# The zeros of the second table in the second edge stage, with 56 pairs gathered ahead

## The chip, the core and the metric

The kernel runs on one core of a Trainium2 chip. The metric is the device time of one execution in microseconds (us), the median of several runs. The engines are TensorE (PE), VectorE (DVE), ScalarE (ACT), GpSimd (POOL) and SyncE (SP); SyncE issues most of the DMAs, GpSimd the indirect ones (gathers and scatters).

## What is computed

Two graph layers over 100000 nodes (160 features: 64 scalars, 32 vectors of 3) and 25000 edges, each followed by a residual sum and a layer norm:

```python
def reference(x, src, dst, edge_attr_3, edge_attr_4, edge_attr_64, edge_attr_8, node_vec1, ...):
    edge_index = jnp.stack([src, dst])
    x = _layernorm(x + _L0_gnn_ref(x, edge_attr_3, edge_attr_64, ..., edge_index), axis=-1)
    x = _layernorm(x + _L1_gnn_ref(x, node_vec1, edge_attr_4, edge_attr_8, ..., src, dst), axis=-1)
    return x

# a layer, in short
w = act(edge_feature @ fc1) @ fc2              # weights of each edge
xs, xv = node rows of one end of the edge      # gather
tp = products of w, xs, xv and the edge's direction
agg = segment_sum(tp, other end, num_segments=100000)   # scatter with addition
out = f(agg @ W_out, x @ W_skip)               # per node
```

## The kernel before

Edges are taken in 98 pairs of tiles (`PAIRS`, 2 x 128 edges each) and 49 quads (`QUADS`, two pairs); nodes in 196 groups of 512. The program has four stages, one after the other: edge stage 0, node stage 0, edge stage 1, node stage 1. An edge stage ends, for TensorE and SyncE, with the wait for `L.scattered`, which counts the landed scatters; only then are the sums read by the node stage.

A table of sums in HBM belongs to each layer: `sums0` (101376 rows of 192 words) and `sums1` (101376 rows of 161 words). A table has to be zeroed before the first scatter adds to it. `zero_part` issues one write of zeros from an SBUF tile: 2 x 128 rows of `ZERO_W[k]` words. Before, `ZERO_W` is (2376, 483), which makes 32 writes of 2376 KB for `sums0` and 132 of 483 KB for `sums1`.

An edge stage, engine by engine:

- SyncE (`sync_edges`, L343 the zeros, L353 the hidden rows, L358 the key rows) loops over the pairs. For a pair it loads two blocks of hidden rows, at most 7 pairs ahead of TensorE; for every second pair the key rows of a quad (256 KB), 4 quads ahead. In stage 0, from pair 1 on, it issues one write of zeros of `sums0` for each pair, with at most three in flight (it waits for the third write back). From pair 32 on (`FIRST_ZERO1`) it issues two writes of zeros of `sums1` for each pair, without a wait.
- GpSimd (`pool_edges`) gathers the node rows of a pair with two indirect DMAs (L442), at most 7 pairs in flight and 40 pairs ahead of TensorE, and adds a quad's sums to the table with four (L455), after those of the quad before have landed. Its order is: gather up to `gathers_ahead + gathers_per_quad * q` pairs, then scatter quad q. Layer 0 has 56 ahead and one pair for each quad, layer 1 has 8 ahead and two pairs for each quad. The first scatter also waits for all zeros of its table. In layer 0 every seventh gather carries a power of 14 columns (L434).
- TensorE, ScalarE and VectorE compute the messages of a pair and the sums of a quad. ScalarE copies a quad's sums into one of 17 slots (`ACC_SLOTS`), which come free when a quad's scatters have landed. The matmuls of L647 are one group of ten instructions for each pair.

Of the kernel before, what the change touches and what calls it, by code (L numbers as in the profile page):

```python
# [40 lines left out]


QUADS = PAIRS // 2
ZERO_W = (2376, 483)
ZERO_DMAS = (TABLE * OUT0 // P // (2 * ZERO_W[0]), TABLE * OUT1 // P // (2 * ZERO_W[1]))
FIRST_ZERO1 = 32
HID_SLOTS, KEY_SLOTS, GATHERS = 7, 4, 7
GOT_SLOTS, ACC_SLOTS = 40, 17
NORM_PAIRS = 7
# [9 lines left out]
class Turn:  # L59
# [8 lines left out]
    @property  # L68
    def n(self):
        return self.unroll * self.i + self.offset  # L70
# [41 lines left out]
def build_gnn(nc, t_in, out):  # L112
# [11 lines left out]
    with ctx:  # L124
        def sb(name, shape, dt=fp32):
            return ctx.enter_context(nc.sbuf_tensor(name, shape, dt))
# [4 lines left out]
        def sem(name):  # L131
            return ctx.enter_context(nc.semaphore(name))

        def ring(name, n):
            return [sem(f"{name}_{k}") for k in range(n)]
# [38 lines left out]
        s_zero_tile = sem("zero_tile_ready")  # L174
        s_first = sem("first_loads")
        ZERO_SLOTS = 3
        s_zeroed = [ring("sums0_zeroed", ZERO_SLOTS), [sem("sums1_zeroed")]]
        s_constants = sem("constants_ready")
        s_spare = sem("spare_ready")
        s_zeros = sem("zeros_ready")  # L180
# [5 lines left out]
        arena = sb("arena", [P, GOT_SLOTS * 2 * ROW + ACC_SLOTS * 4 * OUT0])  # L186
        zeros = sb("zeros", [P, ZERO_W[0]])
        edge_hid = [[sb("hid%d_%d" % (k, b), [P, TILE]) for b in range(HID_SLOTS)] for k in range(2)]
# [18 lines left out]
        def edge_layer(k):  # L207
            L = Layer(k)
            L.w = 224 if k == 0 else 192
            L.xv = 160 if k == 0 else V3  # L210
            L.x = S + L.xv
            L.blocks = [(0, 128), (128, 128)] + ([(256, 96)] if k == 0 else [])
            L.out = OUT0 if k == 0 else OUT1
            L.sa_w = 128 if k == 0 else V + OUT1
            L.vo = 96 if k == 0 else 1 + S
            L.hidden_dram = t_in["hidden_in_%d" % k]
            L.gather_key = cols_i["dst_cols" if k == 0 else "src_cols"]
            L.key_i = cols_i["src_cols" if k == 0 else "dst_cols"]
            L.key_rows = t_in["src_rows" if k == 0 else "dst_rows"]
            L.rows = t_in["x_rows"] if k == 0 else x1_rows  # L220
            L.sums = sums0 if k == 0 else sums1
            L.gathers_ahead = 56 if k == 0 else 8
            L.gathers_per_quad = 1 if k == 0 else 2
            n = lambda x: "%s_%d" % (x, k)
            L.hid = edge_hid[k]
            L.got = [arena[:, b * 2 * ROW:(b + 1) * 2 * ROW].rearrange("p (a w) -> p a w", a=2) for b in range(GOT_SLOTS)]
            at = GOT_SLOTS * 2 * ROW
            L.acc = [arena[:, at + b * 4 * OUT0:at + b * 4 * OUT0 + 4 * L.out].rearrange("p (a w) -> p a w", a=4) for b in range(ACC_SLOTS)]
            L.wx = [t[:, :, 0:L.w + L.x] for t in edge_wx]
            L.prod = edge_prod  # L230
            L.t0, L.t1, L.t2 = edge_t
            L.dot, L.cross = edge_dot, edge_cross
            L.pT = edge_pT
            L.msg = [t[:, 0:4 * L.out].rearrange("p (a w) -> p a w", a=4) for t in edge_msg]
            L.outer = sb(n("outer"), [P, 2, L.out])
            L.key = sb(n("key"), [P, 2 * PAIRS])
            L.away = sb(n("away"), [P, 2 * PAIRS])
            L.sidx = sb(n("sidx"), [P, 2 * PAIRS], i32)
            L.scattered, L.features_up, L.lhs_ready = sem(n("scattered")), sem(n("features_up")), sem(n("lhs_ready"))
            L.wx_done, L.x_ready, L.products_ready = sem(n("wx_done")), sem(n("x_ready")), sem(n("products_ready"))  # L240
            L.pt_done, L.pt_ready, L.m_done = sem(n("pt_done")), sem(n("pt_ready")), sem(n("m_done"))
            L.msg_ready, L.same_ready, L.sidx_ready = sem(n("msg_ready")), sem(n("same_ready")), sem(n("sidx_ready"))
            L.c_done, L.acc_ready = sem(n("c_done")), sem(n("acc_ready"))
            L.before_ready, L.move_ready = sem(n("before_ready")), sem(n("move_ready"))
            L.t0_ready, L.dot_ready, L.outer_ready = sem(n("t0_ready")), sem(n("dot_ready")), sem(n("outer_ready"))
            if k == 0:
                L.cross_parts, L.cross_ready = sem(n("cross_parts")), sem(n("cross_ready"))
            else:
                L.geo_ready = sem(n("geo_ready"))
            return L  # L250

        def filled(k, total, slots, n):

            return k * len(range(n % slots, total, slots)) + n // slots + 1

        layers = [edge_layer(0), edge_layer(1)]


# [80 lines left out]
        def zero_part(engine, k, i):  # L339

            w = ZERO_W[k]
            parts = (sums0, sums1)[k].rearrange("r w -> (r w)").rearrange("(n p a w) -> n p a w", p=P, a=2, w=w)
            engine.dma_start(parts[i], zeros[:, 0:w].unsqueeze(1).to_broadcast((P, 2, w))).then_inc(s_zeroed[k][i % len(s_zeroed[k])], 16)  # L343

        def sync_edges(sp, L):
            h = HIDDEN[L.k]
            zero0 = zero1 = 0
            for n in range(PAIRS):
                b = n % HID_SLOTS
                if n >= HID_SLOTS:  # L350
                    sp.wait_ge(L.features_up, n - HID_SLOTS + 1)
                for a in range(2):
                    sp.dma_start(L.hid[b][a * h:(a + 1) * h, :], L.hidden_dram[:, (2 * n + a) * TILE:(2 * n + a + 1) * TILE]).then_inc(hidden_loaded[b], 16)  # L353
                if n % 2 == 0:
                    q = n // 2
                    if q >= KEY_SLOTS:
                        sp.wait_ge(L.same_ready, q - KEY_SLOTS + 1)
                    sp.dma_start(edge_krow[q % KEY_SLOTS][:, :].rearrange("p (a w) -> p a w", a=2),  # L358
                                 L.key_rows[n:n + 2, :].unsqueeze(0).to_broadcast((P, 2, 2 * TILE))).then_inc(krow_loaded[q % KEY_SLOTS], 16)
                if L.k == 0 and n >= 1:  # L360
                    while zero0 < min(n, ZERO_DMAS[0]):
                        if zero0 == 0:
                            sp.wait_ge(s_zero_tile, 1)
                        if zero0 >= ZERO_SLOTS:
                            sp.wait_ge(s_zeroed[0][zero0 % ZERO_SLOTS], 16 * (zero0 // ZERO_SLOTS))
                        zero_part(sp, 0, zero0)
                        zero0 += 1
                if L.k == 0 and n >= FIRST_ZERO1:
                    while zero1 < min(2 * (n - FIRST_ZERO1 + 1), ZERO_DMAS[1]):
                        zero_part(sp, 1, zero1)  # L370
                        zero1 += 1

        def sync_nodes(sp, L):
            lead = 8 if L.k == 0 else 14
# [29 lines left out]
        @block.sync  # L404
        def _(sp):
            sp.dma_start(vec[:, :, :].rearrange("p t c -> p (t c)"), t_in["edge_vec"]).then_inc(s_first, 16)
            for n in cols_i:
                sp.dma_start(cols_i[n][:, :], t_in[n]).then_inc(s_first, 16)
            for n in ("in_v_0", "out_sa_0", "out_dc_0", "out_b_0"):
                sp.dma_start(wt[n][:, :], t_in[n]).then_inc(s_setup, 16)  # L410
            for a in range(2):
                sp.dma_start(wt["fc2_in_s_0"][a * S:(a + 1) * S, :], t_in["fc2_in_s_0"][(1 - a) * S:(2 - a) * S, :]).then_inc(s_setup, 16)
            sp.wait_ge(s_skip_zero, 1)
            for a in range(2):
                sp.dma_start(fc1[0][a * S:(a + 1) * S, a, S:2 * S], t_in["fc1_0"]).then_inc(s_setup, 16)
            sync_edges(sp, layers[0])
            sp.wait_ge(layers[0].scattered, 64 * QUADS)
            sync_nodes(sp, nodes[0])
            sync_edges(sp, layers[1])
            sp.wait_ge(layers[1].scattered, 64 * QUADS)  # L420
            sync_nodes(sp, nodes[1])
            wait_stored(sp, nodes[1])
# [755 lines left out]
```

## Time and profile before

| | us |
|---|---|
| median of 3 runs | 2825.99 (2822.41 to 2826.76) |
| the profiled execution | 2838.76 |
| its span | 2837.0 |
| TensorE busy in the span | 2450.5 (86%) |
| GpSimd busy in the span | 2118.2 (75%) |
| VectorE busy in the span | 2080.1 (73%) |
| ScalarE busy in the span | 1785.9 (63%) |

By the first reads of the tables and the first gathers of the second layer, edge stage 0 lasts to 848.9, node stage 0 to about 1536, edge stage 1 to 2190.6, and node stage 1 to the end. Shares of the whole span mix these four stages; each has to be read by itself. In the rows below the times are from the start of the span, a line number is that of the kernel, and what stands behind an arrow is what ended the idle time.

### The profile page before, as it was taken

How to read it: one execution, taken by the hardware profiler on the slowest of the kernel's cores; microseconds unless marked ns; L12 is line 12 of the kernel's file. 1: busy time of each engine (PE TensorE's matmuls, PEld its weight loads, DVE VectorE, ACT ScalarE, POOL GpSimd, SP SyncE). 2: the span in 40 equal slices, each digit the busy share in tenths (PEclk: the TensorE clock that was granted, in tenths of full speed). 3: DMA queues.
4: the chain of work that ended last, by engine and by line, in shares of the span. 5: the costliest groups of instructions: out<-in, count | busy, mean ns of one | idle time of the engine just before them, and what ended most of it. 6: DMA issues, size and time to landing. Idle time of an engine off the chain costs nothing.

```text
span 2837.0 us, 65541 instructions
## 1 busy us (share of the span) xinstructions
PE 2450.5 (86%) x18244; PEld 2331.4 (82%) x18244; DVE 2080.1 (73%) x9067; ACT 1785.9 (63%) x4087; POOL 2118.2 (75%) x2139
## 2 busy tenths in 40 slices
PE   6999999766629999999997988888886799999997
PEld 5888999756629999999996988888885788888886
DVE  5767788534416787888786776666664799999998
ACT  3444555322208899999896444444442699999998
POOL 7842677777866676777676688888886688899888
PEclk9999999877869999999998999999998899999999
DMA  9999999877549899999894445454544899999994
GB/s 361 412 414 318 262 230 234 177 147 148 84 46 329 298 314 303 300 319 307 301 315 161 70 73 76 72 75 73 75 73 71 309 318 317 316 315 316 317 317 174
DMA packets 324751, 648.07 MB, mean 228 GB/s; under 512 B 41264, under 2 KB 146736, under 8 KB 316336
## 3 DMA queue, kind: packets, MB, share of 16 engines
q1 hardware_dynamic: 248144, 576.92, 60.8%
q0 software_dynamic: 75264, 67.79, 17.1%
q8 instruction: 81, 1.33, 0.2%
q14 instruction: 142, 1.16, 0.1%
q10 hardware_dynamic: 1120, 0.88, 0.1%
HBM read 338.00 MB, written 307.42 MB: 228 GB/s over the span
## 4 chain that ended last, share of the span: by engine, by line
PE 56%; issue 17%; DMA 9%; POOL 7%; DVE 6%; ACT 4%; SPq 1%; POOLq 1%; DVEq 0%; ACTq 0%
PE wide L647 8%; PE wide L624 6%; PE wide L722 6%; PE wide L721 5%; DMA sums<-zeros 5%; PE wide L719 4%; PE wide L671 4%; PE wide L668 4%; PE wide L657 3%; ACT arena L838 3%; PE wide L634 3%; PE wide L625 3%; PE wide L706 3%; PE wide L707 3%; DVE wide L1057 2%
## 5 line engine op out<-in xcount | busy, mean ns | idle before, releaser
L455 POOL DMA_INDIRECT sums<-arena,sidx x392 | 644.9, 1645 | 282.7 <-issue 188.1
L838 ACT ACTIVATE arena<-arena,node_shift,node_rstd 128x160 f32<-128x160 f32 x1568 | 684.5, 510 | 13.2 <-POOL node_shift L581 10.5
L721 PE MATMUL wide<-w_skip_s,same 128*128 128x96 f32 (+1 forms) x3136 | 586.3, 269 | 60.1 <-DVE arena L1068 59.9
L722 PE MATMUL wide<-w_skip_v,same 128*128 128x96 f32 x3136 | 631.3, 283 | 0.0
L721 PEld LDWEIGHTS wide<-w_skip_s,same 128*128 128x128 f32 x3136 | 498.3, 192 | 99.8 <-issue 99.3
L473 POOL TENSOR_TENSOR node_rstd<-node_varp,minus_half 128x4 f32<-128x4 f32 x392 | 398.0, 1015 | 210.3 <-DVE node_varp L1042 158.2
L722 PEld LDWEIGHTS wide<-w_skip_v,same 128*128 128x128 f32 x3136 | 480.1, 193 | 0.0
L823 ACT ACTIVATE same<-wide 128x1024 f32<-128x1024 f32 x392 | 393.3, 1004 | 89.2 <-PE wide L707 89.2
L755 ACT ACTIVATE wx<-wide 128x896 f32<-128x896 f32 (+1 forms) x196 | 164.4, 839 | 401.8 <-PE wide L625 401.8
L985 DVE BATCH_NORM_STATS2 node_stats<-arena 128x6 f32<-128x160 f32 x1568 | 392.0, 315 | 0.1
L706 PE MATMUL wide<-ident,arena 128*128 128x128 f32 x1568 | 365.9, 274 | 1.8 <-DMA arena<-sums 1.8
L707 PE MATMUL wide<-ident,arena 128*128 128x128 f32 x1568 | 365.7, 274 | 0.0
L647 PE MATMUL wide<-msg,same 128*128 128x192 f32 (+1 forms) x1960 | 326.7, 313 | 3.1 <-DVE msg L969 2.0
L657 PE MATMUL wide<-hid,w_fc 128*128 128x128 f32 x784 | 135.5, 299 | 215.7 <-issue 154.4
L488 POOL TENSOR_TENSOR arena<-arena 128x640 f32<-128x640 f32 x196 | 281.0, 1433 | 50.8 <-DVE arena L1008 34.5
L657 PEld LDWEIGHTS wide<-hid,w_fc 128*128 128x128 f32 x784 | 115.0, 204 | 233.7 <-issue 215.2
L647 PEld LDWEIGHTS wide<-msg,same 128*128 128x128 f32 x1960 | 294.2, 190 | 4.2 <-DVE msg L969 2.6
L1057 DVE SCALAR_TENSOR_TENSOR wide<-wide,by_cos,arena 128x160 f32<-128x160 f32 x784 | 243.8, 383 | 57.8 <-POOL by_cos L552 54.5
L624 PE MATMUL wide<-w_fc_in_s,hsT 128*128 128x288 f32 (+1 forms) x784 | 264.4, 420 | 4.5 <-ACT xvT L783 4.5
L442 POOL DMA_INDIRECT arena<-in_x_rows,dst_cols x196 | 210.0, 1072 | 57.9 <-issue 57.4
L575 POOL TENSOR_TENSOR arena<-arena,by_sin 128x640 f32<-128x640 f32 x196 | 245.5, 1253 | 5.2
L442 POOL DMA_INDIRECT arena<-x_rows,src_cols x196 | 196.9, 1004 | 65.2 <-issue 57.3
(112 smaller groups left out, 5324.8 us busy)
## 6 DMA issues: line engine op xcount, KB each, us to landing
sums<-zeros SPq DMA_DIRECT2D x32, 2376.0 KB, 22.3
arena<-sums SPq DMA_DIRECT2D x196, 384.0 KB, 5.1
sums<-zeros SPq DMA_DIRECT2D x132, 483.0 KB
arena<-in_x_rows SPq DMA_DIRECT2D x196, 322.0 KB, 4.2
x_rows<-arena SPq DMA_DIRECT2D x196, 322.0 KB, 3.9
arena<-x_rows SPq DMA_DIRECT2D x196, 322.0 KB, 3.8
arena<-sums SPq DMA_DIRECT2D x196, 322.0 KB, 4.9
out_rows<-arena SPq DMA_DIRECT2D x196, 320.0 KB, 3.5
```

The costliest lines, as they stand in the source:

```text
L442: gp.indirect_dma_start(L.got[b][:, a, :], None, L.rows, bass.IndirectOffsetOnAxis(ap=L.gather_key[:, 2 * n + a:2 * n + a + 1], axis=0)).t ...
L455: gp.indirect_dma_start(L.sums, bass.IndirectOffsetOnAxis(ap=L.sidx[:, 4 * q + tile:4 * q + tile + 1], axis=0), L.acc[q % ACC_SLOTS][:, po ...
L473: nc.gpsimd.tensor_tensor(node_rstd[b][:, :], node_varp[b][:, :], minus_half[:, 0:J], ALU.pow).then_inc(L.rstd_ready, 1)
L624: mm(pWX[:, a, 0:end], edge_hsT[t % 2][:, a * TILE:(a + 1) * TILE], fc2_in_s[:, :], start=True, stop=True)
L647: last = mm(C[:, pos, :], same[:, at:at + TILE], msg[:, a, :], start=a == tile, stop=a == 3)
L706: nc.tensor.transpose(xt[:, j * P:(j + 1) * P], x[:, j, 0:P], ident[:, :])
L707: last = nc.tensor.transpose(xt[:, (J + j) * P:(J + j + 1) * P], x[:, j, D - P:D], ident[:, :])
L721: mm(o[:, j, 0:so], xT[:, j * P:(j + 1) * P], ws[:, 0:so], start=L.k == 1, stop=L.k == 1)
L722: last = mm(o[:, j, so:so + V3], xT[:, (J + j) * P:(J + j + 1) * P], wv[:, :], start=L.k == 1, stop=L.k == 1 or j % 2 == 1)
L823: f(node_xT[b][:, :], xt_psum[b][:, 0:XT], ACT.Copy).then_inc(L.xt_ready, 1)
L838: last = f(res[:, j, :], y[:, j, :], ACT.Identity, bias=node_shift[b][:, j:j + 1], scale=node_rstd[b][:, j:j + 1])
L985: last = nc.vector.bn_stats(node_stats[:, j, :], node_y[t.slot(Y_RING)][:, j, :])
```

## The change

The zeros of `sums1` are written from the start of edge stage 1, by the same loop that writes those of `sums0` in stage 0: one write for each pair from pair 1 on, at most three in flight. Their rows are 2277 words, so that 28 writes of 2277 KB replace the 132 of 483 KB. Layer 1 gathers 56 pairs ahead and then one pair for each quad, as layer 0 does. The semaphores of the second table's zeros become a ring of three.

```diff
-ZERO_W = (2376, 483)
+ZERO_W = (2376, 2277)
 ZERO_DMAS = (TABLE * OUT0 // P // (2 * ZERO_W[0]), TABLE * OUT1 // P // (2 * ZERO_W[1]))
-FIRST_ZERO1 = 32
...
-        s_zeroed = [ring("sums0_zeroed", ZERO_SLOTS), [sem("sums1_zeroed")]]
+        s_zeroed = [ring("sums%d_zeroed" % k, ZERO_SLOTS) for k in range(2)]
...
-            L.gathers_ahead = 56 if k == 0 else 8
-            L.gathers_per_quad = 1 if k == 0 else 2
+            L.gathers_ahead = 56
+            L.gathers_per_quad = 1
...
-            zero0 = zero1 = 0
+            zeroed = 0
...
-                if L.k == 0 and n >= 1:
-                    while zero0 < min(n, ZERO_DMAS[0]):
-                        if zero0 == 0:
-                            sp.wait_ge(s_zero_tile, 1)
-                        if zero0 >= ZERO_SLOTS:
-                            sp.wait_ge(s_zeroed[0][zero0 % ZERO_SLOTS], 16 * (zero0 // ZERO_SLOTS))
-                        zero_part(sp, 0, zero0)
-                        zero0 += 1
-                if L.k == 0 and n >= FIRST_ZERO1:
-                    while zero1 < min(2 * (n - FIRST_ZERO1 + 1), ZERO_DMAS[1]):
-                        zero_part(sp, 1, zero1)
-                        zero1 += 1
+                while n >= 1 and zeroed < min(n, ZERO_DMAS[L.k]):
+                    if zeroed == 0:
+                        sp.wait_ge(s_zero_tile, 1)
+                    if zeroed >= ZERO_SLOTS:
+                        sp.wait_ge(s_zeroed[L.k][zeroed % ZERO_SLOTS], 16 * (zeroed // ZERO_SLOTS))
+                    zero_part(sp, L.k, zeroed)
+                    zeroed += 1
```

## Rows read from the trace of the kernel before

**Rows 1.** The chain that ended last: start us, us, what; pieces of both edge stages.

```profile
418.87 1.63 PE wide L647 x10
425.10 1.63 PE wide L647 x10
...
845.01 3.50 DMA sums<-arena,sidx
...
1600.91 1.38 PE wide L647 x10
...
1606.28 1.38 PE wide L647 x10
...
2187.28 3.36 DMA sums<-arena,sidx
```

**Rows 2.** Timeline of GpSimd: start us, us, instruction, idle before; both edge stages.

```profile
253.42 1.66 POOL L455 DMA_INDIRECT sums<-arena,sidx  x1 [73.25 <-issue]
...
701.70 1.62 POOL L455 DMA_INDIRECT sums<-arena,sidx  x1 [2.08 <-DMA sums<-arena,sidx]
...
715.11 1.62 POOL L455 DMA_INDIRECT sums<-arena,sidx  x1 [0.30 <-issue]
...
779.48 1.62 POOL L455 DMA_INDIRECT sums<-arena,sidx  x1 [0.30 <-issue]
...
839.44 1.55 POOL L455 DMA_INDIRECT sums<-arena,sidx  x1 [2.81 <-DMA sums<-arena,sidx]
...
1537.64 1.06 POOL L442 DMA_INDIRECT arena<-x_rows,src_cols  x1 [5.79 <-issue]
...
1571.38 1.62 POOL L455 DMA_INDIRECT sums<-arena,sidx  x1 [13.79 <-ACT arena L771]
...
2151.52 1.62 POOL L455 DMA_INDIRECT sums<-arena,sidx  x1 [0.30 <-issue]
...
2181.70 1.55 POOL L455 DMA_INDIRECT sums<-arena,sidx  x1 [3.08 <-issue]
```

**Rows 3.** GpSimd's instructions grouped (busy us, mean ns): 345 to 500, 715 to 780, 1740 to 2150.

```profile
L455 POOL DMA_INDIRECT sums<-arena,sidx x50 | 90.9, 1818 | 29.1 <-issue 12.5 <-DMA sums<-arena,sidx 8.8 <-ACT arena L771 7.8
L442 POOL DMA_INDIRECT arena<-in_x_rows,dst_cols x24 | 25.5, 1062 | 7.1 <-issue 6.9 <-DVE sidx L909 0.2
...
L455 POOL DMA_INDIRECT sums<-arena,sidx x25 | 40.8, 1632 | 7.6 <-issue 7.3 <-ACT arena L771 0.3
...
L455 POOL DMA_INDIRECT sums<-arena,sidx x128 | 205.6, 1606 | 39.0 <-issue 37.2 <-PE wide L660 1.8
L442 POOL DMA_INDIRECT arena<-x_rows,src_cols x127 | 128.2, 1010 | 38.7 <-issue 33.2 <-ACT arena L771 5.5
```

**Rows 4.** Stretches: length, busy PE PEld DVE ACT POOL, PEclk, DMA share, GB/s.

```profile
60.00:120.00 60.00, 56.68 (x396) 53.79 (x395) 45.85 (x166) 28.41 (x64) 48.19 (x43) 1.00 1.02 413
345.00:500.00 155.00, 155.00 (x1097) 149.66 (x1096) 125.31 (x457) 78.83 (x174) 121.89 (x76) 1.00 0.99 236
715.00:780.00 65.00, 47.18 (x264) 44.30 (x264) 29.26 (x107) 18.76 (x42) 53.92 (x37) 0.82 0.50 71
1600.00:2150.00 550.00, 483.58 (x3248) 452.74 (x3246) 379.62 (x1546) 231.91 (x513) 446.07 (x342) 0.97 0.49 73
```

**Rows 5.** Timeline of SyncE's issues: start us, us, instruction; zeros, and stage 1's first load.

```profile
60.39 0.59 SPq L343 DMA_DIRECT2D sums<-zeros  x1
...
168.56 0.59 SPq L343 DMA_DIRECT2D sums<-zeros  x1
...
184.26 0.59 SPq L343 DMA_DIRECT2D sums<-zeros  x1
...
224.21 0.59 SPq L343 DMA_DIRECT2D sums<-zeros  x1
...
230.51 4.53 SPq L343 DMA_DIRECT2D sums<-zeros  x3
...
1534.65 0.72 SPq L353 DMA_DIRECT2D hid<-in_hidden_in  x2
```

## What the change is predicted to do

> **What bounds the kernel now.** I read the chain of work that ended last first. It splits the program into four stretches that are passed one after the other: edge stage 0 up to the last scatter of the first table, node stage 0, edge stage 1 up to the last scatter of the second table, node stage 1. Both edge stages end in the same way: the chain runs through a scatter whose landing lets the node stage begin (issued at 845.01, landed 3.50 us later; issued at 2187.28, landed 3.36 us later) [rows 1]. TensorE and SyncE both wait for that landing, so what counts is when GpSimd reaches its last scatter. The change touches nothing in the node stages; I take them as they are.
>
> Next the timeline of GpSimd, by the first scatter of each quad (two pairs, four scatters). In edge stage 0 quad 0 starts at 253.42 after an idle of 73.25 us, and quad 48 starts at 839.44: 586.0 us for 48 periods. In edge stage 1 quad 0 starts at 1571.38, quad 45 at 2151.52 and quad 48 at 2181.70 [rows 2]. So a period of stage 1 is 580.14/45 = 12.89 us while there is something to gather, and 30.18/3 = 10.06 us after that. The periods of stage 0 vary more: about 15 us near quad 0, 10.73 us in the six between 715.11 and 779.48, and 59.96/6 = 9.99 us in the six from 779.48 to 839.44, where nothing is gathered.
>
> The grouped instructions of GpSimd explain the 12.89: a scatter lasts 1606 ns and a gather 1010 ns in stage 1 [rows 3], each with the 0.30 us of issue that stands before the row at 715.11 [rows 2]. Four scatters and four gathers (two pairs each quad) are 4 x 1.906 + 4 x 1.310 = 12.86 us. GpSimd is never idle there. It is the bound of edge stage 1, and TensorE is not: where TensorE has its input it does a pair in 5.38 us (1600.91 to 1606.28) [rows 1], 10.75 us a quad. In stage 0 TensorE does a pair in 6.23 us (418.87 to 425.10) [rows 1], 12.46 us a quad, and holds this until the 17 accumulators are full; from 500 on its share falls and the granted clock shows 0.82 in the stretch from 715 [rows 4]. It is then following GpSimd.
>
> **Edge stage 0: what is removed.** 132 writes of zeros of the second table (966 words by 128 partitions, 65.3 MB in all) go from SyncE's queue. They begin after the last zeros of the first table. Stage 0 keeps the 32 writes, its 56 pairs gathered ahead, and so its first scatter nearly where it is. The last of the 32 is issued at 230.51 in one row with two of the removed ones [rows 5]; the interval between two writes had been 39.95/6 = 6.66 us (184.26 to 224.21) [rows 5], three are in flight, and so without the removed ones the last should land near 230.51 + 3 x 6.66 = 250.5 instead of 253.4. Gain 2.9 us.
>
> Then the periods. While the zeros of the second table run, the DMA engines are 0.99 busy (345 to 500); when they are gone, 0.50 [rows 4]. With them a scatter instruction lasts 1818 ns, without them 1632 ns [rows 3], and at times GpSimd waits for the landing before it can issue the next quad. What is left of a period with two gathers is bounded from below by the stage 1 rows: 4 x 1.906 + 2 x 1.310 = 10.24 us. From above by the 1818 ns: 4 x 2.118 + 2 x 1.37 = 11.2 us, plus waits. The nearest row is the stretch 715.11 to 779.48, with two gathers, the same code and no zeros: 10.73 us. There VectorE is 45% busy (29.26 of 65 us) against 81% when TensorE is at full pace [rows 4], which may lengthen GpSimd's instructions a little. I take 10.75. Six of the 42 periods also hold a power of 14 columns; the period from 701.70 to 715.11 holds one and takes 13.41, so 2.7 more each. The sum: 250.5 + 42 x 10.75 (451.5) + 6 x 2.7 (16.2) + 59.9 = 778.1 against 839.44. **Stage 0 gains 61.3 us.** TensorE doesn't take over: about 67 pairs are left at 250, 67 x 6.23 = 417 us, so it is done near 668 and never finds the accumulators full, since 12.46 us a quad is slower than 10.75.
>
> **Edge stage 1: what is added.** The 28 writes (4554 words by 128 partitions, 2.33 MB each) are put into SyncE's queue from pair 1 on, with a wait for the third write back. Behind that wait are queued the hidden rows and key rows of the following pairs, and TensorE and VectorE wait for these. GpSimd's first scatter waits for all 28. Before, it waited for quad 0's accumulator and came at 1571.38.
>
> When are they written? SyncE issues its first load of the stage at 1534.65 [rows 5]; two loads, a key row and two loads on, the first zeros go at about 1536.5. Stage 0's intervals are the measure: 14 of them from 60.39 to 168.56, 7.73 us each, beside the gathers, and 6.66 without them [rows 5]. Scaled with the size (2277/2376 = 0.958) they are 7.41 and 6.38. GpSimd starts its gathers at 1537.64 [rows 2] and needs 112 x 1.31 = 147 us, to about 1685. Until then 20 writes, then 8 x 6.38 = 51 us: 1736. The filling of the queue adds some us and the smaller hidden rows (8 rows for 64) take some away; I leave these two against each other. From below: the DMA engines moved 413 GB/s from 60 to 120 [rows 4]; 65.3 MB of zeros, 9.2 MB of gathers and 3.7 MB of key rows take 190 us, so 1727. From above: stage 0's whole 243.5 us for 32, unscaled, is 7.6 each, so 1750. Of the 147 us of gathers, all lie under this wait: they have cover, and cost nothing.
>
> From then on a quad has two gathers in place of four. 12.89 - 2 x 1.31 = 10.27 us; 0.1 more because two gathers (2.9 us with their issue) only just cover the landing of the scatters, which costs the same 2.8 us in the periods without gathers. I take 10.35, between 10.24 and 10.73. TensorE needs 10.75 a quad but is some 12 quads ahead by 1736 (one pair per 7.4 us); it would only decide if the backlog of 12 were lost, and it loses 0.4 us a quad. So quad 48 starts at 1736 + 42 x 10.35 (434.7) + 59.9 = 2230.6 against 2181.70. **Stage 1 loses 48.9 us.**
>
> The net is 48.9 - 61.3 = -12.4 us. The profiled execution took 2838.76 us (its span 2837.0 and 1.8 around it) and would take 2826.4; the median of the three runs is 2825.99, 12.8 lower, and I carry the difference over to it: **2813.6 us**, 0.44% faster.
>
> **A rule against this change.** The DMA instructions of GpSimd lasted 1818 ns at 81% of VectorE and 1606 ns at 69% (379.62 of 550 us) [rows 3, 4]. The Trainium skill says in GPSIMD Engine Reference, Key points, that GpSimd shares its SBUF interfaces with VectorE and contends with those of its instructions that are in a two-port mode or have two inputs in SBUF. By that rule the 1818 ns would be VectorE's doing and would remain without the zeros, which is rival 1 below; the 1632 ns at 45% of VectorE agree with either.
>
> **Rivals.** 1. *GpSimd's instructions stay long beside a VectorE at full pace* (slower). The place is the 42 periods of stage 0, the price 4 x 2.118 + 2 x 1.37 = 11.2, with some waits 11.4 us; stage 1 then goes to 10.6, as VectorE is busier there than before. Stage 0 gains 839.4 - (250.5 + 478.8 + 16.2 + 59.9) = 34 us, stage 1 loses 59.5: +25, 2851 us. Alone it decides from 10.75 + 12.4/42 = 11.05 us a period in stage 0. For it speaks that 10.73 was only seen with VectorE at 45%; against it, that stage 1 has 1606 ns at 69%. 2. *All goes by the floor*: 10.3 us in stage 0, the landing of the zeros at 1727 and 10.27 after it. Gain 80, loss 36.5: -43.5, 2782.5 us. 3. *The zeros are slower than in stage 0*: rows of 9108 bytes, which begin at odd words, a slower start beside the gathers and the last stores; landed at 1755, a loss of 68: +6.6, 2832.6 us. 4. *The gathers ahead do not shorten the periods*: if the landing of a quad's scatters, and not GpSimd's instructions, set 12.89 us, the change doesn't do in stage 1 what it says, and the whole delay of the zeros is paid: 1736 + 42 x 12.89 + 59.9 - 2181.7 = 155.6 lost, +94, 2920 us. Against it: the periods without gathers take 10 us, landing included.
>
> **How the numbers follow.** Forecast 0.45, rival 1 0.22, rival 2 0.18, rival 3 0.10, rival 4 0.05. A measurement of this kernel tells 0.2% (5.7 us) from no change. The forecast stands on the difference of two sums with about 10 us of doubt together, so of its 0.45 some 0.34 is faster, 0.10 within, 0.01 slower. Rival 2 is faster; rival 1 and 4 slower, with 0.01 of rival 1 within; rival 3 is slower by 0.07 and within by 0.03. Together: faster 0.52, same 0.14, slower 0.34. The forecast's own range is 2800 to 2826. For 8 in 10 it goes down to 2785, which leaves out half of rival 2, and up to 2846, which leaves out half of rival 1 and rival 4.
>
> **What would show it.** In the profile after: GpSimd's quad 0 near 250 and its quad 48 near 778 in stage 0, with scatters of about 1.65 us and no fall of TensorE's busy share before 660; SyncE issuing 28 zeros from some 2 us after its first load of stage 1, 7.4 and then 6.4 us apart; quad 0 of stage 1 about 200 us after the stage's start (35 us before), and 495 us from quad 0 to quad 48. Stage 1 would be 49 us longer, stage 0 61 us shorter. A stage 0 that ends within 10 us of 839 would refute the step on the periods, a quad 0 of stage 1 over 220 us after the stage's start the one on the zeros, and a period there above 10.9 us the one on the gathers.

## The result, and the profile after

The changed kernel took 2854.47 us (median of 4 runs, 2851.59 to 2858.54) against 2826.38 us of the kernel before on the same chip: ratio 1.0093, 95% interval 1.0076 to 1.011. It is 28.1 us slower. The prediction was 2813.6 us, 12.4 us faster, with a range of 2785 to 2846. The profiled execution took 2851.59 us, its span 2849.8.

In the changed kernel the gathers are L436, the scatters L449, the power L428, the zeros L342. The timeline of GpSimd, the first scatters of quad 0, 42 and 48 in each edge stage and the first gather of stage 1:

```profile
253.02 1.66 POOL L449 DMA_INDIRECT sums<-arena,sidx  x1 [73.91 <-issue]
...
738.22 1.84 POOL L449 DMA_INDIRECT sums<-arena,sidx  x1 [0.30 <-ACT arena L765]
...
798.63 1.55 POOL L449 DMA_INDIRECT sums<-arena,sidx  x1 [2.88 <-DMA sums<-arena,sidx]
...
1487.94 1.06 POOL L436 DMA_INDIRECT arena<-x_rows,src_cols  x1 [5.74 <-issue]
...
1692.88 1.62 POOL L449 DMA_INDIRECT sums<-arena,sidx  x1 [61.44 <-issue]
...
2137.50 1.62 POOL L449 DMA_INDIRECT sums<-arena,sidx  x1 [0.30 <-issue]
...
2196.73 1.55 POOL L449 DMA_INDIRECT sums<-arena,sidx  x1 [2.68 <-DMA sums<-arena,sidx]
```

Against [rows 2] this splits the program into stretches (us; "ahead" is the first gather of stage 1 to its quad 0):

| | to quad 0 | quad 0 to 48 | to stage 1 | ahead | quad 0 to 48 | rest | span |
|---|---|---|---|---|---|---|---|
| before | 253.4 | 586.0 | 698.2 | 33.7 | 610.3 | 655.3 | 2837.0 |
| changed | 253.0 | 545.6 | 689.3 | 204.9 | 503.8 | 653.1 | 2849.8 |

Stage 0 ends 40.8 us earlier (61.3 were predicted). Stage 1, from its first gather to quad 48, takes 708.8 us for 644.1, 64.7 more (48.9 predicted). The two node stages make up 11.1 us, so the spans differ by 12.8 us. The medians differ by 28.1 us. Where the rest lies is the first experiment's question.

GpSimd's instructions, grouped, from 345 to 500 and from 1710 to 2100 (busy us, mean ns, idle before):

```profile
L449 POOL DMA_INDIRECT sums<-arena,sidx x52 | 92.2, 1773 | 26.1 <-issue 14.7 <-DMA sums<-arena,sidx 11.4
L436 POOL DMA_INDIRECT arena<-in_x_rows,dst_cols x26 | 28.1, 1080 | 7.8 <-issue 7.8
...
L449 POOL DMA_INDIRECT sums<-arena,sidx x147 | 239.0, 1626 | 49.6 <-issue 42.4 <-ACT arena L765 5.2 <-DMA sums<-arena,sidx 1.9
L436 POOL DMA_INDIRECT arena<-x_rows,src_cols x74 | 79.8, 1078 | 22.6 <-issue 22.2 <-DMA sums<-arena,sidx 0.3
```

Stretches (length, busy time of PE, PEld, DVE, ACT, POOL, granted clock, DMA share, GB/s):

```profile
345.00:500.00 155.00, 155.00 (x1097) 149.66 (x1096) 125.16 (x456) 79.42 (x175) 121.40 (x79) 1.00 0.49 78
500.00:640.00 140.00, 111.13 (x666) 104.61 (x664) 77.20 (x282) 48.57 (x107) 113.56 (x76) 0.88 0.48 72
...
1750.00:1900.00 150.00, 150.00 (x1063) 142.46 (x1062) 125.23 (x504) 75.43 (x169) 121.86 (x85) 1.00 0.49 73
```

From 345 to 500 the zeros are gone: the DMA share is 0.49 for 0.99, 78 GB/s for 236 [rows 4]. Yet a scatter still lasts 1773 ns there, for 1818 [rows 3]. VectorE's busy time is the same, 125.2 and 125.3 us. Waits for landings (the figure behind `<-DMA`) still hold GpSimd up for 11.4 us in these 13 quads.

SyncE's issues of zeros: the last of stage 0, the first of stage 1, and four later ones:

```profile
230.29 0.59 SPq L342 DMA_DIRECT2D sums<-zeros  x1
...
1486.87 0.64 SPq L342 DMA_DIRECT2D sums<-zeros  x1
...
1519.27 0.54 SPq L342 DMA_DIRECT2D sums<-zeros  x1
...
1626.34 0.54 SPq L342 DMA_DIRECT2D sums<-zeros  x1
...
1640.57 0.54 SPq L342 DMA_DIRECT2D sums<-zeros  x1
...
1671.38 0.54 SPq L342 DMA_DIRECT2D sums<-zeros  x1
```

In stage 1 there are 14 intervals from 1519.27 to 1626.34, 7.65 us each, beside the gathers, and 5 from 1640.57 to 1671.38, 6.16 us each, after them. GpSimd was through with its gathers and idle for 61.44 us when the last zeros had landed.

### The profile page after: what moved, and what is told of

Its sections match the earlier page's. It is cut to its first block, busy times and chain, and to the rows that moved or that the text cites. A ratio compares the mean times of both kernels' runs of the same rounds, so it can differ in the third digit from the quotient of the medians.

```text
span 2849.8 us, 65438 instructions
## 1 busy us (share of the span) xinstructions
PE 2446.4 (86%) x18244; PEld 2326.7 (82%) x18244; DVE 2081.6 (73%) x9067; ACT 1785.1 (63%) x4087; POOL 2122.3 (74%) x2139
## 4 chain that ended last, share of the span: by engine, by line
PE 50%; DMA 16%; issue 16%; POOL 6%; DVE 6%; ACT 4%; SPq 1%; POOLq 0%; DVEq 0%; ACTq 0%
DMA sums<-zeros 11%; PE wide L641 7%; PE wide L716 6%; PE wide L715 5%; PE wide L618 5%; PE wide L713 4%; PE wide L665 3%; DMA hid<-in_hidden_in 3%; ACT arena L832 3%; PE wide L662 3%; PE wide L651 3%; PE wide L628 3%; PE wide L700 3%; PE wide L701 3%; PE wide L619 2%
## 5 line engine op out<-in xcount | busy, mean ns | idle before, releaser
L449 POOL DMA_INDIRECT sums<-arena,sidx x392 | 645.9, 1648 | 303.9 <-issue 245.3
L436 POOL DMA_INDIRECT arena<-in_x_rows,dst_cols x196 | 208.9, 1066 | 58.1 <-issue 57.1
L436 POOL DMA_INDIRECT arena<-x_rows,src_cols x196 | 199.8, 1020 | 65.2 <-issue 63.9
```

What stands on the lines that cost most here:

```text
L436: gp.indirect_dma_start(L.got[b][:, a, :], None, L.rows, bass.IndirectOffsetOnAxis(ap=L.gather_key[:, 2 * n + a:2 * n + a + 1], axis=0)).t ...
L449: gp.indirect_dma_start(L.sums, bass.IndirectOffsetOnAxis(ap=L.sidx[:, 4 * q + tile:4 * q + tile + 1], axis=0), L.acc[q % ACC_SLOTS][:, po ...
```

## The experiments

The runs fell on several chips, and the kernel before took 2826 to 2867 us on them. So ratios are to the kernel before of the same chip, and stretches are compared between profiles.

**1. The kernel before again (b0).** No edit.

> The kernel before, unchanged, to see in which stretch its profiled execution (span 2837.0) is longer than its median (2826). From the last scatter quad of edge stage 0 to the first load of edge stage 1 it took 695.2 us, the changed kernel 686.4. If that stretch was an odd one, it comes out near 686 here, the span near 2825, and the edge stages as before (quad 0 at 253, quad 48 at 839, 647 us for stage 1). If the changed kernel really made node stage 0 faster, the stretch stays near 695.

It took 2862.21 us in one run; the kernel before of that chip 2867.22. Node stage 0 (quad 48 to the first gather) took 693.7 us, between 698.2 and 689.3; over the profiles of this study other than those of experiment 5 it runs from 689 to 700 without order, 689 and 698.5 for the changed kernel itself. So the 9 us between the first two profiles are no larger than that spread. The edge stages before it and after it do not agree equally well:

```profile
253.58 1.66 POOL L455 DMA_INDIRECT sums<-arena,sidx  x1 [78.00 <-issue]
...
870.33 1.55 POOL L455 DMA_INDIRECT sums<-arena,sidx  x1 [2.86 <-DMA sums<-arena,sidx]
```

That is 616.8 us for 586.0 in stage 0, while quad 0 to 48 of stage 1 took 609.8 for 610.3. With the narrow zeros running, stage 0 differs by 31 us between executions or chips; GpSimd's idle time beyond 0.3 us before scatters was 109.5 us for 69.1. On the first chip the median's span is 2824.6; less 253.4, 643.9 and 653.5 for the steady stretches and 695.2 for node stage 0 (the mean of twelve profiles) it leaves about 579 us for stage 0. This is an estimate, and no better than the 5 us or so by which node stage 0 varies. By it the profile I predicted from was, at 586.0, some 7 us on the slow side in the stretch that the change relieves.

**2. The changed kernel again (a1).** No edit.

> The changed kernel as it is, on the chip of this series, where its neighbours run. The first pair of profiles gave 545.6 us from quad 0 to quad 48 of stage 0 and 708.8 from the first gather to quad 48 of stage 1. A kernel before whose stage 0 took 616.8 us (on another chip) and not 586.0 shows that the cost of the narrow zeros differs between chips. Expected: the changed kernel's two edge stages stay within 5 us of those values on any chip; the ratio to the kernel before depends on what that one's stage 0 takes here: 1.009 where it takes 570 to 580, under 1 where it takes 617.

2856.8 us, ratio 1.0084 (1.0054 to 1.0114), stage 0 537.1 us, stage 1 710.8 us. Stage 0 missed the 5 us by 3.5, the rest held. The loss is the same on a second chip. Stage 0 itself differs by 8.5 us between the two profiles of the changed kernel; smaller differences in it say nothing.

**3. The gathers ahead without zeros in stage 1 (e4).** A kernel that never zeroes the second table gave no result, since its sums then start from undefined memory. Here the zeros stay in stage 0, as wide writes:

```diff
-ZERO_W = (2376, 483)
+ZERO_W = (2376, 2277)
...
-                    while zero1 < min(2 * (n - FIRST_ZERO1 + 1), ZERO_DMAS[1]):
+                    while zero1 < min((n - FIRST_ZERO1) // 2, ZERO_DMAS[1]):
...
-            L.gathers_ahead = 56 if k == 0 else 8
-            L.gathers_per_quad = 1 if k == 0 else 2
+            L.gathers_ahead = 56
+            L.gathers_per_quad = 1
```

> The kernel before with the second table's zeros as 28 wide writes in stage 0 (one for every second pair from pair 34 on), and with the gathers of layer 1 as in the changed kernel (56 ahead, one pair for each quad). No write of zeros is left in stage 1. Theory: the order of the gathers gives and costs nothing by itself, since GpSimd has the same instructions to issue: quad 0 of stage 1 comes 150 us after the first gather, quad 48 at 150 + 42 x 10.5 + 60 = 651, against 643.6 with 8 ahead, so about 7 us slower, and the changed kernel's stage 1 (708.8) is this plus 58 us of waiting for zeros. Rival: 56 ahead is itself what loses: over 665.

2833.08 us, ratio 0.9998 (0.9984 to 1.0011). Stage 1, first gather, quad 0 and quad 48:

```profile
1518.83 1.06 POOL L442 DMA_INDIRECT arena<-x_rows,src_cols  x1 [5.86 <-issue]
...
1667.69 1.87 POOL L455 DMA_INDIRECT sums<-arena,sidx  x1 [0.30 <-issue]
...
2175.19 1.55 POOL L455 DMA_INDIRECT sums<-arena,sidx  x1 [2.97 <-issue]
```

Quad 0 comes 148.9 us after the first gather, with no idle time before it. The stage takes 656.4 us, 12 us more than with 8 pairs ahead (expected 7), and the changed kernel takes 54.4 more than this in the profile on the same chip. That is the price of the wait for the zeros by itself; the order of the gathers costs the rest. VectorE is busier there than with 8 pairs ahead (186.65 us of the 220 from 1750 to 1970, 85%, for 69% [rows 4]), and the scatters are longer. From 1690 to 2100:

```profile
L455 POOL DMA_INDIRECT sums<-arena,sidx x155 | 259.8, 1676 | 51.1 <-issue 46.2 <-DMA sums<-arena,sidx 4.6 <-ACT arena L771 0.3
```

With 8 pairs ahead a scatter lasts 1606 ns [rows 3]. Over the 168 scatters of 42 quads the difference is about 12 us.

**4. VectorE's inputs (e2, twice).** In the changed kernel, seven instructions of each pair of edge stage 0 have one input in SBUF in place of two; the products of layer 0 are therefore not the reference's. Two of the seven:

```diff
-v.tensor_tensor(vec3(L.t1[:, :, :]), xv[:, :, :, 1:4], geo(g, 2), ALU.mult)
+v.tensor_scalar(vec3(L.t1[:, :, :]), xv[:, :, :, 1:4], 1.0, None, ALU.mult)
...
-v.tensor_tensor(L.cross[:, :, :], L.t1[:, :, :], L.t2[:, :, :], ALU.subtract).then_inc(L.cross_ready, 1)
+v.tensor_scalar(L.cross[:, :, :], L.t1[:, :, :], 1.0, None, ALU.mult).then_inc(L.cross_ready, 1)
```

> The changed kernel, with seven of VectorE's instructions of a pair of edge stage 0 turned from two inputs in SBUF into a scaling of one of them (the products are then not those of the reference). Theory: VectorE's instructions with two SBUF inputs stretch GpSimd's DMA instructions; the scatters of 250 to 500 fall from 1754 ns to about 1600 to 1640, quad 0 to quad 48 of stage 0 from 545.6 to about 525 us, the time by about 20 us to 2834. Rival: it is the full pace of the other engines or the DMA traffic, whatever VectorE reads: the scatters stay within 30 ns of 1754 and the time within 5 us of 2854.

> The changed kernel with seven of VectorE's instructions of a pair of edge stage 0 turned from two SBUF inputs to one (the products are then not those of the reference), again on this chip. Expected as in the first run: scatters of quads 0 to 20 near 1645 ns and 527 us from quad 0 to quad 48 of stage 0, against 537 to 546 of the changed kernel.

Stage 0 took 527.1 and 526.8 us, against 545.6 and 537.1. The first run's ratio of 0.9953 (0.9931 to 0.9975) is to the chip whose kernel before took 2867; the second's is 1.0041 (1.0024 to 1.0057), between the changed kernel and no change. The stage came out as expected (525), the time did not: 2852.02 us in the first run for 2834 expected, on a chip where kernels with the narrow zeros are slow and the changed kernel was not run; 2841.87 in the second. From 345 to 500, in the second run, the scatters and gathers:

```profile
L449 POOL DMA_INDIRECT sums<-arena,sidx x56 | 92.5, 1651 | 21.6 <-issue 15.1 <-DMA sums<-arena,sidx 5.6 <-PE wide L654 0.9
L436 POOL DMA_INDIRECT arena<-in_x_rows,dst_cols x28 | 29.0, 1035 | 8.1 <-issue 8.1
```

1651 ns for 1773 and 1718 in the two profiles of the changed kernel. But the new instructions are also shorter, and VectorE was busy 110.3 us of these 155 for 125.2. So this pair doesn't tell the number of inputs from the busy time. The next does.

**5. Two more instructions, with two inputs or with one (e5, e6).** The same place in VectorE's stream, before a pair's messages; the results go nowhere:

```diff
+        extra = [sb("extra%d" % x, [P, 320]) for x in range(2)]
...
+                if s >= 0 and L.k == 0:
...
+                    for x in range(2):
+                        v.tensor_tensor(extra[x][:, :], earlier[:, 0:320], earlier[:, TILE:TILE + 320], ALU.mult).then_inc(s_extra, 1)
```

That is e5. In e6 the last line is

```diff
+                        v.tensor_reduce(extra[x][:, 0:80], earlier[:, 0:320].rearrange("p (a c) -> p a c", c=4), AX.X, ALU.add).then_inc(s_extra, 1)
```

> The changed kernel, where VectorE does two more instructions for each pair of edge stage 0, in its idle time before a pair's messages: products of 320 columns with both inputs in SBUF, into a tile that nobody reads. Theory: two SBUF inputs stretch GpSimd's DMA instructions; the scatters of quads 0 to 20 go from about 1750 to 1800 ns or more, and quad 0 to quad 48 grows by 3 to 15 us. Rival (not the inputs): as e6, within 3 us of it.

> As e5, but the two added instructions are sums of 320 columns with one input in SBUF, of about the same duration. Theory: no effect on GpSimd; scatters and quad 0 to quad 48 of stage 0 within 3 us of the changed kernel of the same series. Rival: it is VectorE's busy time that counts, and both e5 and e6 grow alike.

From 345 to 500, for e5 the added instruction, GpSimd's scatters, and the stretch:

```profile
L976 DVE TENSOR_TENSOR extra<-earlier 128x320 f32<-128x320 f32 x50 | 22.1, 481 | 0.0
...
L451 POOL DMA_INDIRECT sums<-arena,sidx x51 | 100.4, 1969 | 18.1 <-issue 14.9 <-DMA sums<-arena,sidx 2.2 <-PE wide L656 0.9
...
345.00:500.00 155.00, 155.00 (x1097) 149.66 (x1096) 145.00 (x506) 78.86 (x174) 130.27 (x77) 1.00 0.46 76
```

and for e6:

```profile
L976 DVE TENSOR_REDUCE extra<-earlier 128x80 f32<-128x320 f32 x50 | 21.7, 473 | 0.0
...
L451 POOL DMA_INDIRECT sums<-arena,sidx x52 | 91.8, 1766 | 27.5 <-DMA sums<-arena,sidx 14.0 <-issue 13.4
...
345.00:500.00 155.00, 155.00 (x1097) 149.69 (x1096) 144.87 (x506) 78.89 (x174) 120.31 (x78) 1.00 0.50 77
```

The scatters of the changed kernel on the same chip (experiment 2), from 345 to 500:

```profile
L449 POOL DMA_INDIRECT sums<-arena,sidx x54 | 92.8, 1718 | 25.0 <-issue 14.4 <-DMA sums<-arena,sidx 10.6
```

VectorE is equally busy in both (145.0 and 144.9 us, 94%), with instructions of 481 and 473 ns. With two inputs in SBUF a scatter lasts 1969 ns and quad 0 to 48 takes 568.5 us; with one input 1766 ns and 545.7 us. Against 1718 ns and 537.1 us, two inputs cost 31 us (3 to 15 were expected) and one input 8.6 (within 3 expected). But 545.7 is also what the first profile of the changed kernel shows, so the 8.6 us are not clear of the spread; the 22.8 us between e5 and e6 are. The theory held, and its size was too small. So at the same busy time it matters what VectorE's instructions are, and how busy it is matters less, if at all. The two added instructions differ in more than their inputs: e5's write 320 columns, e6's 80. In experiment 4 the columns written stayed as they were and the scatters still became shorter, so the columns alone don't explain both experiments, while the second input does. Busy time in the one and columns in the other could; no run separates them.

The totals (2916.23 and 2885.21 us) can't be used for this, as stages without the added instructions changed as well. Node stage 0 took 673 us in both runs, for 698.5 in experiment 2, and the last stretch 712 and 709 for 653, with a granted clock of 0.93 from 2300 to 2700 for 1.00 in the changed kernel. The two added tiles move the addresses of the tiles laid out behind them. That this is the cause is my guess, and no run tests it.

**6. Wide zeros in stage 0, with 8 pairs ahead (e3, twice; e7).** e3 is the kernel before with e4's first two edits alone. e7 halves the writes:

```diff
-ZERO_DMAS = (TABLE * OUT0 // P // (2 * ZERO_W[0]), TABLE * OUT1 // P // (2 * ZERO_W[1]))
+ZERO_DMAS = (TABLE * OUT0 // P // (2 * ZERO_W[0]), TABLE * OUT1 // P // ZERO_W[1])
...
-            parts = (sums0, sums1)[k].rearrange("r w -> (r w)").rearrange("(n p a w) -> n p a w", p=P, a=2, w=w)
...
+            rows = 2 - k
+            parts = (sums0, sums1)[k].rearrange("r w -> (r w)").rearrange("(n p a w) -> n p a w", p=P, a=rows, w=w)
...
-                    while zero1 < min(2 * (n - FIRST_ZERO1 + 1), ZERO_DMAS[1]):
+                    while zero1 < min(n - FIRST_ZERO1 - 1, ZERO_DMAS[1]):
```

> The kernel before, with the zeros of the second table still in edge stage 0 but as 28 writes of 2277 words, one for every second pair from pair 34 on. Theory: what the zeros cost stage 0 is DMA time, and wide rows need less of it; the first six periods fall from 15.3 us to about 12, the later ones to about 11.7, and the time goes to about 2800. Rival: any zeros in stage 0 hold up the landing of the scatters, wide ones in larger blocks even more: the periods stay over 12.2 us and the time is 2820 or more.

> The kernel before with 28 wide writes of the second table's zeros in stage 0, again, beside the next two and a kernel before of the same chip. Expected: quad 0 to quad 48 of stage 0 near 573 us as on two other chips, stage 1 643.6, and so 2815 to 2820, about 0.5% under a kernel before of 2826 to 2834.

> As e3, but each write holds one row for each partition and not two: 56 writes of 1.17 MB, one for every pair from pair 34 on. Theory: a landing of scatters that falls behind a write waits for what is left of it, so the loss goes with the size of the block; the idle time before scatters in stage 0 falls from 60 to about 45 us, the stage from 573 to about 560 us. Rival: it is the bytes that cost, and half blocks twice as often cost the same: 570 to 576.

e3: 2817.74 us beside a kernel before of 2867.22, ratio 0.9846 (0.9802 to 0.9889), and 2816.85 beside 2830.34, ratio 0.9955 (0.9936 to 0.9974). Stage 0 took 573.6, 567.6 and, in e4, 572.5 us. The narrow zeros gave 616.8 on the chip of the first of these and 586.0 on the chip of the result; on the other two the kernel before was timed but not profiled. So the width of the rows is worth 0.4% to 1.5%, by the chip. The first six periods were 14.2 and 14.0 us, not 12: while the writes begin, any zeros hold up the landings. The rival of e3 was right there; the time fell between the 2800 of the theory and the 2820 of the rival. e7 took 2819.42 us, ratio 0.9958 (0.9942 to 0.9975), stage 0 570.0 us: its theory fell, as writes of half the size cost the same (567.6 us beside it with whole ones). The second profile of e3, from quad 0 to quad 48 of stage 0:

```profile
252.82 1.66 POOL L455 DMA_INDIRECT sums<-arena,sidx  x1 [75.56 <-issue]
...
820.46 1.55 POOL L455 DMA_INDIRECT sums<-arena,sidx  x1 [2.80 <-DMA sums<-arena,sidx]
```

**7. As many zeros in stage 1 as the gathers hide (e8), and more gathers ahead (e9).** e8 is the changed kernel with 9 writes in stage 0:

```diff
+            early = 9
+            zeroed = 0 if L.k == 0 else early
...
+                if L.k == 0 and n >= 34:
+                    while zero1 < min((n - 34) // 6 + 1, early):
+                        zero_part(sp, 1, zero1)
+                        zero1 += 1
...
-                while n >= 1 and zeroed < min(n, ZERO_DMAS[L.k]):
+                while n >= 1 and zeroed < min(n + (early if L.k == 1 else 0), ZERO_DMAS[L.k]):
```

> The changed kernel with 9 of the 28 wide writes in stage 0 (one for six pairs from pair 34 on) and 19 in stage 1. Theory: in stage 1 as many zeros are free as land while GpSimd issues its 112 gathers (about 150 us, 19 to 20 writes at 7.5 us); quad 0 comes about 150 us after the first gather in place of 205, stage 1 is 656 to 662 as without zeros there (e4: 656.4), and stage 0 loses a third of the 30 us: about 550. Time about 2810 to 2818. Rival: the gathers themselves are slowed by the zeros, and quad 0 stays over 165 us.

e9 also sets `L.gathers_ahead = 70 if k == 0 else 56`.

> e8 (9 wide writes of the second table's zeros in stage 0, 19 in stage 1) with 70 pairs gathered ahead in layer 0 in place of 56. GpSimd is idle for 72 us before quad 0 there; 28 more gathers take 38 us of it. Theory: two gathers hide under the 2.8 us that GpSimd would wait for the landing anyway, so 14 quads fewer with gathers gain only the rest: the stretched gathers and the late landings, 0.3 to 0.8 us each, 4 to 11 us in all, stage 0 from 551 to 540 to 547, the time 0.65 to 0.9% under the kernel before. Rival: GpSimd's issue time counts in full (2.7 us a quad): 38 us less.

e8: 2813.12 us (2812.48 to 2816.66), ratio 0.9942 (0.9925 to 0.996). First gather, quad 0 and quad 48 of stage 1:

```profile
1497.17 1.06 POOL L442 DMA_INDIRECT arena<-x_rows,src_cols  x1 [5.74 <-issue]
...
1647.86 1.62 POOL L455 DMA_INDIRECT sums<-arena,sidx  x1 [6.69 <-issue]
...
2156.49 1.55 POOL L455 DMA_INDIRECT sums<-arena,sidx  x1 [2.68 <-DMA sums<-arena,sidx]
```

Quad 0 comes after 150.7 us, with an idle time of 6.69 us where the changed kernel has 61.44, and stage 1 takes 659.3 us. Stage 0 takes 551.2. All of this came as expected. Of the change's two effects this keeps most of the gain in stage 0 and avoids most of the loss in stage 1. It is not shown to be better than wide zeros in stage 0 alone: e3 on the same chip took 2816.85 us (2808.34 to 2822.97), and the intervals of the two ratios overlap. Between their profiles e8 gains 16.4 us in stage 0 and loses 19.3 in stage 1. e9 took 2816.0 us on another chip, ratio 0.9924 (0.9912 to 0.9937), stage 0 546.6 us; quad 0 is 5 us later there (258.08). A quad without gathers waits for the landing instead: 81.9 us of such idle time for 44.8. The 28 gathers brought forward gained 4.6 us in the stage, as its theory said (4 to 11), and not 38; this is between two chips, within their spread, and the later quad 0 takes it back (quad 48 at 804.67 for 803.85). The intervals of e8 and e9 overlap.

## Why the prediction was wrong

The measured median lies 40.9 us above the forecast of 2813.6. Between the two profiles the stage 0 sum was 20.5 us too low and that of stage 1 15.8, less the 11.1 of the node stages. The other 15.7 are the shift from profile to median: I carried over that the kernel before lay 12.8 us below its profile, and the changed kernel's median lies 2.9 above its own. None of the three signs that I had named as refuting a step appeared: stage 0's quad 48 came at 798.63 and not within 10 us of 839, quad 0 of stage 1 came 207.9 us after the start and not over 220, a period there took 10.59 us and not over 10.9. The signs were set too wide. Each term was too kind by less than that, and the gain and the loss were close enough for the misses together to turn the sign.

**That GpSimd is the bound of both edge stages** held. In every profile TensorE and SyncE went on to the node stage only when quad 48's scatters had landed, and where GpSimd's instructions changed (experiments 4 and 5) stage 0 followed. For stage 1 see below: its period stood for long at TensorE's pace.

**The last zeros of stage 0 land at 250.5**: they landed for a quad 0 at 253.02. The two removed writes issued with them had not delayed them. 2.5 us.

**10.75 us a period in stage 0** is the largest miss of the first profile, and the step that failed: that two gathers cover the landing of the scatters. Less the 6 powers at 2.7 us, the 42 periods from 253.02 to 738.22 took 11.17 us each, 10.96 in the second profile: 17.5 and 9 us more than predicted. The instructions are as long as 10.75 asks for (scatters of 1.70 and gathers of 1.08 us on average over the 42 periods make 10.75). Missing is the waiting: 30.3 us of idle time beyond 0.3 us before scatters in the stage, 15 of them in the six periods without gathers, which had their own term. The other 15 are most of the 17.5; in the second profile they are 11.6. Why landings come late without the zeros is open. I had taken over from a stretch without such waits that two gathers cover the landing. That stretch had VectorE at 45% and TensorE at the pace of the gathers, and quads 0 to 22 did not.

**TensorE never waits and is done near 668**: wrong. Its share falls in the stretch from 500 to 640, above. The chain there, with shorter pieces left out:

```profile
530.38 1.63 PE wide L641 x10
...
536.61 1.63 PE wide L641 x10
538.24 3.68 issue
...
548.42 1.63 PE wide L641 x10
550.04 3.88 issue
```

The next pair's gathers were issued at 537.80 and 539.13, the matmuls that need them began at 541.91, and so from pair to pair. By 538 TensorE had begun 79 pairs, and 79 had been gathered: it had caught up with the gathers. I had put the fall in the kernel before down to the accumulators. As GpSimd decides, the fall need not cost anything; from then on VectorE is less busy beside GpSimd too (77.20 us of 140 from 500 to 640).

**The zeros of stage 1**: 7.65 us each beside the gathers for 7.41, and 6.16 after them for 6.38. Scaling with the row length was too kind in the first part. Quad 0 came 207.9 us after the stage's first load, for 201.4: 6.5 us.

**10.35 us a period in stage 1**: measured 10.59 (444.6 us for 42). Gathers rose from 1010 ns [rows 3] to 1078, scatters from 1606 to 1626. From quad 15 to 25 the period was 10.74 to 10.75 us nine times out of eleven, twice TensorE's 5.38 us, without a wait. Timeline of GpSimd in two of them:

```profile
1905.85 1.66 POOL L449 DMA_INDIRECT sums<-arena,sidx  x1 [0.30 <-issue]
1907.82 1.58 POOL L449 DMA_INDIRECT sums<-arena,sidx  x1 [0.30 <-issue]
1909.70 1.86 POOL L449 DMA_INDIRECT sums<-arena,sidx  x1 [0.30 <-issue]
...
1916.59 1.66 POOL L449 DMA_INDIRECT sums<-arena,sidx  x1 [0.30 <-issue]
1918.56 1.57 POOL L449 DMA_INDIRECT sums<-arena,sidx  x1 [0.30 <-issue]
1920.43 1.88 POOL L449 DMA_INDIRECT sums<-arena,sidx  x1 [0.30 <-issue]
```

The same instruction of the quad is stretched each time. In experiment 3, without zeros in stage 1, the periods of quads 4 to 28 are 10.74 to 10.76 us too. I read this as GpSimd falling into step with VectorE's instructions, which follow TensorE; no run here tests it, and so it stays open whether GpSimd or TensorE sets the pace there. This term was 9.9 us too low, as much as the period of stage 0 in the second profile (9).

**The node stages as they are**: they differ by 11.1 us between the profiles, without order over the others. The 12.8 us between my sum for the profile (2826.4) and the forecast belong here: I had noticed that the profile of before stood above the median and carried it over as an even shift. By the estimate of experiment 1 some 7 of these us lay in stage 0, where the change acts, and so they were part of the 61.3 and were subtracted twice. With 579 us for stage 0 before, and 542 in the same way for the changed kernel, the change gains 37 us in stage 0 and loses about 66 in stage 1. That this gives the measured 28 us is by construction, since 579 and 542 are what the medians leave; the measured pair is 40.8 and 64.7.

**The rivals.** The outcome is that of rival 1, 2851 us with a gain of 34 and a loss of 59.5, to which I gave 0.22. The outcome doesn't make the rival right in its sum. Its mechanism is there: at the same busy time a scatter lasted 1969 ns in e5 and 1766 in e6. The Trainium skill's rule (GPSIMD Engine Reference, Key points: contention with VectorE's instructions in a two-port mode or with two inputs in SBUF) agrees with these two numbers. Its size was smaller: the average scatter was 1.70 us and not the 1.82 of the rival, and waits for landings and the later zeros made up the rest. Rival 2 (floors everywhere) is out. Rival 3's lateness of the zeros was 6.5 us and not 19. Rival 4 is out: the period fell from 12.89 to 10.59 us.

**The verdict on the change**: it moved 65.3 MB of writes from a place where they cost 37 to 41 us (narrow, beside the scatters) to one where 54 us of them have no cover, and paid 12 us for the order of the gathers. Only as many writes are nearly free in stage 1 as land during 112 gathers, about 19 of 28. e8, which does that, beats both kernels: 0.58% under the kernel before on its chip. But wide rows in stage 0 with nothing moved (e3) give 0.45% on that chip, and e8 is not clear of that: what is shown to help is wide rows, not the move.

## What to carry to other kernels

Before work is moved under a cover, divide the cover by the work's own interval (here 147 us of gathers by 7.65 us a write) and move only what fits; the remainder is paid in full at the head of a serial chain. When an edit makes two changes (here wider writes and another place for them), run each alone first: here the width alone gave most of what could be had. A period of the engine that bounds a stage is to be taken from a stretch in which its neighbours run at the pace they will have, waits included, and not from one that only shares the traffic. And a profile that lies 12 us above the median is to be explained stretch by stretch before 12 us are predicted from it.

## What the runs showed of the hardware that I had not expected

- GpSimd's scatter instructions lasted 1766 ns beside added one-input instructions of VectorE and 1969 ns beside two-input ones of the same length, at 94% of VectorE in both. The former wrote 80 columns, the latter 320.
- Narrow zeros (rows of 1932 bytes) beside the scatters made a stage of 586.0 us in one profile and 616.8 in another of the same kernel; wide ones (9108 bytes) 567.6 to 573.6 in three profiles on three chips, one of them that of the 616.8.
- Halving the wide writes from 2.33 to 1.17 MB changed nothing: 570.0 us.
- In two runs with two more tiles of 320 columns, allocated ahead of others and untouched in the node stages, the last stretch took 709 and 712 us for 653, and node stage 0 took 673 for 698.5. The cause is open.
